# Routing the first feed-forward batch, and loading gate and up weights, inside the state-space stage of a decoder layer

## What was changed

The routing of batch 0 moves into the state-space stage: its scores and ranks go between the steps of the last batch, and its softmax, comparison and masks between the operations of that batch's finish. The transposed input of batch 0 and the routing weights are loaded during the last batch. Gate and up weights are loaded into the buffer that held the attention output projection, once that is used up. Identity, router weight and comparison mask are loaded once, at the start of the state-space stage, and TensorE's first wait there covers them. The feed-forward stage begins with its first products. Its hidden rows and some masks move into buffers of the earlier stages.

```diff
@@ state-space stage, start of SyncE and TensorE
                 sp.dma_start(ctx_t[:, 1], io["ctx_t"][1]).then_inc(ctx_in[1], 16)
                 sp.dma_start(ctx_t[:, 0], io["ctx_t"][2]).then_inc(ctx_in[0], 16)
+                sp.dma_start(w_r[:], io["w_r"]).then_inc(weights, 16)
+                sp.dma_start(before[:], io["before"]).then_inc(weights, 16)
...
-                pe.wait_ge(weights, 64)
+                pe.wait_ge(weights, 16 * 6)
@@ SyncE, last batch and after its rows
+                        if n == 5 and b == B - 1:
+                            sp.wait_ge(projected, (B - 1) * ET)
+                            sp.wait_ge(x2_t_stored, 16)
+                            sp.dma_start(x2_t_0, io["x2_t"][0]).then_inc(soon_in, 16)
+                            sp.dma_start(a_gu, io["a_gu"]).then_inc(soon_in, 16)
...
+                sp.wait_ge(o_sum, B * TT)
+                for at in range(0, FC * P, 3 * P):
+                    cols_of = slice(at, min(at + 3 * P, FC * P))
+                    loaded = io["base_weights"] if at == 0 else io["more_weights"]
+                    sp.dma_start(w_gu[:, :, :, cols_of], io["w_gu"][:, :, :, cols_of]).then_inc(loaded, 16)
                 sp.wait_ge(x2_ready, B)
@@ TensorE
+                def score():
+                    pe.wait_ge(soon_in, 32)
+                    pe.wait_ge(soft_kept, (B - 1) * ET)
+                    for tt in range(TT):
+                        for k in range(DC):
+                            mm = nc.tensor.matmul(p_x[:, 0, tt * E:(tt + 1) * E], x2_t_0[:, k, tt * P:(tt + 1) * P],
+                                                  w_r[:, k], start=(k == 0), stop=(k == DC - 1))
+                    mm.then_inc(scores, 1)
+                def rank(side):
+                    if side == 0:
+                        pe.wait_ge(shifted, 1)
+                    for k in range(DC):
+                        mm = nc.tensor.matmul(p_x[:, side], a_gu[:, side, k], x2_t_0[:, k], ...)
+                    mm.then_inc(rank_sum, 1)
+                def turn_masks():      # 16 transposes of wide into p_y
...
+                        if b == B - 1 and i == SCORE:     # 50
+                            score()
+                        if b == B - 1 and i == RANK_U:    # 54
+                            rank(1)
+                        if b == B - 1 and i == RANK_G:    # 60
+                            rank(0)
...
                 for lt in range(TT):
                     turn_gated(B - 1, lt)
+                turn_masks()
@@ ScalarE, after the walk
+                keep_rank(1)
+                exp_shifted()
+                keep_rank(0)
                 deviation(2 * B - 1)
                 norm_2(B - 1)
                 for k in range(DC):
                     keep_x2_t(B - 1, k)
+                    if k < 2:
+                        keep_share(k)
@@ VectorE
+                        if b == B - 1 and i == SHIFT_S:   # 58
+                            shift_scores()
...
-                for lt in range(TT):
+                for lt, between in enumerate((share_of_sum, compare_shares, rank_shares, widen_masks)):
+                    between()
                     add_gated(B - 1, lt)
                 moments(2 * B - 1, x1)
                 scales(2 * B - 1)
+                choose()
@@ feed-forward stage (batch 0 is routed already)
-                for dst, src in ((w_r, "w_r"), (a_gu, "a_gu"), (ident, "ident"), (before, "before")):
-                    sp.dma_start(dst[:], io[src]).then_inc(first_weights, 16)
-                sp.dma_start(x2_t[:, 0], io["x2_t"][0]).then_inc(x2_t_in, 16)
-                for at in range(0, FC * P, 3 * P):
...
+                for dst, src in ((b_gu, "b_gu"), (a_d, "a_d")):
+                    sp.dma_start(dst[:], io[src]).then_inc(lora_weights, 16)
...
-                pe.wait_ge(first_weights, 16 * 4)
-                score(0)
-                rank(0)
-                turn(0)
...
-                route(0)
-                choose(0)
```

More of the change, by code:

```diff
@@ L1756, in ssm_block_stage @@
         N = ET * DS
-        ident = sb("ident", [P, P])
+        ident, w_r, before = io["ident_sb"], io["w_r_sb"], io["before_sb"]
         eps_col = sb("eps_col", [P, 1])
-        w_in = sb("w_in", [P, 2, DI])
+        ctx_t = io["soon"][:, 0:4 * T].rearrange("p (q k t) -> p q k t", q=2, k=2)
+        w_in = io["soon"][:, 4 * T:].rearrange("p (k d) -> p k d", k=2)
+        x2_t_0 = io["soon"][:, 0:4 * T].rearrange("p (k t) -> p k t", k=DC)
+        a_gu = io["soon"][:, 4 * T:].rearrange("p (s k r) -> p s k r", s=2, k=DC)
         w_x = sb("w_x", [P, ET, DR + 2 * DS])
@@ L1763, in ssm_block_stage @@
         neg_a = sb("neg_a", [P, ET, DS])
-        ctx_t = sb("ctx_t", [P, 2, 2, T])
         tap = sb("tap", [P, ET, T])
@@ L1768, in ssm_block_stage @@
         delta = io["shared"][:, 2:4].rearrange("p b (e t) -> p b e t", e=ET)
-        du = sb("du", [P, 2, ET, T])
+        du = io["pair"][:].rearrange("p (q e t) -> p q e t", q=2, e=ET)
+        chosen = du[:, 0].rearrange("p (s k) t -> p s k t", s=2)
+        wide = du[:, 1].rearrange("p q (t r) -> p q t r", t=TT)
+        share = io["shared"][:, 2, 0:2 * T].rearrange("p (s t) -> p s t", s=2)
+        rank_rows = io["shared"][:, 2, 2 * T:4 * T].rearrange("p (s t) -> p s t", s=2)
+        probs = io["shared"][:, 0, 0:11 * TT * E].rearrange("p (q t e) -> p q t e", q=11, t=TT)
+        compare = io["shared"][:, 0, T:T + 2 * TT * E * E].rearrange("p (q t e) -> p q t e", q=2, t=TT)
         b_rows = sb("b_rows", [P, ROWS, T])
@@ L1774, in ssm_block_stage @@
         y_out = tap
-        w_o = sb("w_o", [P, H, D])
-        o_t = sb("o_t", [P, 2, H, P])
+        w_o = io["big"][:, 0:H * D].rearrange("p (h d) -> p h d", h=H)
+        o_t = io["big"][:, H * D:].rearrange("p (q h t) -> p q h t", q=2, h=H)
+        w_gu = io["big"][:, 0:2 * DC * DFF].rearrange("p (s k c) -> p s k c", s=2, k=DC)
         sums = sb("sums", [P, TT, D])
@@ L1830, in ssm_block_stage @@
         x2_t_stored = sem("x2_t_stored")
+        soon_in = sem("soon_in")
+        scores = sem("scores")
+        shifted = sem("shifted")
+        exped = sem("exped")
+        wide_ready = sem("wide_ready")
+        turned = sem("turned")
+        chosen_ready = sem("chosen_ready")
+        share_ready = sem("share_ready")
+        rank_sum = sem("rank_sum")
+        rank_ready = sem("rank_ready")
+        for name in ("base_weights", "more_weights"):
+            io[name] = io["held"].enter_context(nc.semaphore("k_" + name))
         U, DBL, DT, SOFT_EXP, SOFT_LOG, DU = range(ET, ET + 6)
@@ L1835, in ssm_block_stage @@
         DVE_STEPS = {8 + 6 * et: et for et in range(ET)} | {49: DU}
+        SCORE, RANK_U, SHIFT_S, RANK_G = 50, 54, 58, 60
         O_SPAN, O_STEPS = 13, 9
@@ L1976, in turn_x2 @@
                     mm.then_inc(x2_turned, 1)
+                def score():
[10 more added lines that the diff above has]
+                    for k in range(DC):
+                        mm = nc.tensor.matmul(p_x[:, side], a_gu[:, side, k], x2_t_0[:, k],
+                                              start=(k == 0), stop=(k == DC - 1))
+                    mm.then_inc(rank_sum, 1)
+                def turn_masks():
+                    pe.wait_ge(wide_ready, 1)
+                    pe.wait_ge(y_ready, B * ET)
+                    for q in range(4):
+                        for tt in range(TT):
+                            mm = nc.tensor.transpose(p_y[:, q, tt * P:(tt + 1) * P], wide[:, q, tt], ident[:])
+                    mm.then_inc(turned, 1)
                 def sum_state(j):
@@ L2095, in keep_x2_t, with keep_rank, exp_shifted, keep_share @@
                     nc.scalar.copy(x2_t[:, k], p_turn[:]).then_inc(x2_t_ready, 1)
+                def keep_rank(side):
+                    act.wait_ge(rank_sum, 2 - side)
+                    nc.scalar.copy(rank_rows[:, side], p_x[:, side]).then_inc(rank_ready, 1)
+                def exp_shifted():
+                    act.wait_ge(shifted, 1)
+                    nc.scalar.activation(probs[:, 1], probs[:, 0], ACT.Exp).then_inc(exped, 1)
+                def keep_share(slot):
+                    act.wait_ge(turned, 1)
+                    nc.scalar.copy(share[:, slot], p_y[:, 2 + slot]).then_inc(share_ready, 1)
                 def decay(j):
@@ L2230, in add_gated, with shift_scores @@
                     nc.vector.tensor_tensor(x1[:, lt], x1[:, lt], p_turn[:], ALU.add).then_inc(g_added, 1)
+                def shift_scores():
+                    dve.wait_ge(scores, 1)
+                    s = p_x[:, 0, 0:TT * E].rearrange("p (t e) -> p t e", e=E)
+                    nc.vector.tensor_reduce(probs[:, 2, :, 0], s, AX_X, ALU.max)
+                    dve.drain()
+                    nc.vector.tensor_tensor(probs[:, 0], s, spread(probs[:, 2, :, 0:1], [P, TT, E]),
+                                            ALU.subtract).then_inc(shifted, 1)
@@ new lines, in share_of_sum, with compare_shares @@
+                def share_of_sum():
```

(139 more changed lines are left out.)

## What the kernel has to compute

```python
x = _layernorm(x + attention(x, ...))            # gated delta rule, 16 heads
x = _layernorm(x + state_space(ctx, z=x, ...))   # scan over 512 tokens, 16 states
x = _layernorm(x + feed_forward(x, ...))

def feed_forward(x):                              # DFF=1408, E=8 experts, top K=2, rank R=16
    gate_base, up_base = x @ Wg.T, x @ Wu.T
    base_out = silu(gate_base) * up_base @ Wd.T
    probs = softmax(x @ Wr.T)
    topw, topi = top_k(probs, K)
    expert_w = sum(one_hot(topi, E) * topw[..., None], axis=1)
    for e in range(E):
        h = silu(gate_base + x @ Ag[e].T @ Bg[e].T * 2) * (up_base + x @ Au[e].T @ Bu[e].T * 2)
        acc += (h @ Ad[e].T @ Bd[e].T * 2) * expert_w[:, e]
    return base_out + acc
```

## The kernel as it stood

| what | value |
|---|---|
| median of 3 runs | 4435.1 us |
| the profiled execution's own time | 4440.9 us |
| its span | 4439.1 us |
| TensorE busy | 4124.4 us (93%) |
| VectorE busy | 3216.0 us (72%) |
| ScalarE busy | 2271.0 us (51%) |
| state-space stage | about 2915.6 to 3665.2 us |
| feed-forward stage | from 3665.2 us to the end |
| first gate and up product | at 3692.98 us |
| load of 1,024 KB of attention output, issue to landing | 8.5 us (median of 16) |

### Its profile

The page is one execution under the profiler, slowest core; times in us unless marked ns, Lnnn a source line. Parts: engine busy times, 40 slices in busy tenths (PEclk is TensorE's granted clock), DMA queues, the critical chain, the costliest instruction groups (busy, mean ns, idle before and its releaser), DMA issues. The chain is left out here.

```text
span 4439.1 us, 180073 instructions
## 1 busy us (share of the span) xinstructions
PE 4124.4 (93%) x76786; PEld 2578.2 (58%) x76786; DVE 3216.0 (72%) x5520; ACT 2271.0 (51%) x5547; POOL 882.2 (20%) x1800
## 2 busy tenths in 40 slices
PE   7999999999999999999999999857878768999999
PEld 4676776777777767767677676623333334444443
DVE  4888888888888888888888888569999981222211
ACT  4666666666666666666666666434344331111110
POOL 1323232333323233332323233100000000000000
PEclk9999999999999999999999999878889888999999
DMA  2212221221212212121212212142333223000000
GB/s 74 68 59 64 63 66 60 62 67 56 75 52 71 64 59 73 57 69 59 69 59 66 64 59 68 38 133 68 99 85 96 76 73 142 10 19 29 0 19 10
DMA packets 133579, 277.33 MB, mean 62 GB/s; under 512 B 20860, under 2 KB 62352, under 8 KB 129328
## 3 DMA queue, kind: packets, MB, share of 16 engines
q1 hardware_dynamic: 132640, 265.61, 19.3%
q10 hardware_dynamic: 144, 0.20, 0.0%
HBM read 235.09 MB, written 30.67 MB: 60 GB/s over the span
## 5 line engine op out<-in xcount | busy, mean ns | idle before, releaser
L414 PE MATMUL a_pb<-a_x_t,a_w_qkv 128*128 128x512 f32 x1536 | 835.9, 636 | 17.2 <-DMA a_x_t<-in_x_t 8.7
L1293 DVE TENSOR_TENSOR a_nq<-a_nq,a_tot 128x512 f32<-128x512 f32 (+1 forms) x768 | 492.5, 683 | 121.7 <-PE a_pb L437 81.2
L1255 DVE SCALAR_TENSOR_TENSOR a_acc<-a_pb,a_taps,a_acc 128x511 f32<-128x511 f32 (+2 forms) x576 | 425.2, 738 | 41.9 <-ACT a_acc L848 12.9
L1985 PE MATMUL m_p_y<-m_h,m_ident 128*128 128x512 f32 x512 | 283.7, 706 | 121.5 <-DVE m_h L2183 121.5
L437 PEld LDWEIGHTS a_pb<-a_nq,a_ks 128*32 128x32 f32 x20480 | 212.4, 110 | 172.7 <-issue 145.3
L2451 PE MATMUL f_pb<-f_x_t,f_w_gu 128*128 128x512 f32 x704 | 308.0, 592 | 0.0
L414 PEld LDWEIGHTS a_pb<-a_x_t,a_w_qkv 128*128 128x128 f32 x1536 | 239.0, 190 | 99.8 <-issue 67.8
L2505 ACT ACTIVATE f_gate<-f_pb 128x512 f32<-128x512 f32 x132 | 78.8, 597 | 410.6 <-PE f_pb L2451 274.3
L2177 DVE TENSOR_TENSOR_SCAN m_h<-m_da,m_h 128x2048 f32<-128x2048 f32 x64 | 283.2, 4424 | 6.5 <-ACT m_da L2106 1.0
L1657 POOL COPY a_apt<-a_apt_fine 32x256 f32<-32x256 f32 x256 | 100.5, 393 | 907.8 <-DVE a_apt_fine L1311 882.3
L1985 PEld LDWEIGHTS m_p_y<-m_h,m_ident 128*128 128x128 f32 x512 | 112.3, 227 | 283.9 <-DVE m_h L2183 148.7
(11 more groups left out here) (295 smaller groups left out, 8973.8 us busy)
## 6 DMA issues: line engine op xcount, KB each, us to landing
a_rows<-rows SPq DMA_DIRECT2D x192, 512.0 KB, 3.8
a_amp_sums<-amp_sums SPq DMA_DIRECT2D x64, 508.0 KB, 3.7
attn_o<-a_o_t SPq DMA_DIRECT2D x64, 256.0 KB, 2.5
m_b_rows<-ssm_bc SPq DMA_DIRECT2D x64, 256.0 KB, 3.7
m_c_rows<-ssm_bc SPq DMA_DIRECT2D x64, 256.0 KB, 4.5
m_o_t<-attn_o SPq DMA_DIRECT2D x16, 1024.0 KB, 8.5
a_w_qkv<-in_w_qkv SPq DMA_DIRECT2D x48, 256.0 KB, 2.9
f_w_gu<-in_w_gu SPq DMA_DIRECT2D x3, 1536.0 KB, 18.7
```

The lines of the kernel that those rows point to most:

```text
L414: mm = nc.tensor.matmul(pb[:, V_BANK if i == P_V else KQ_BANK], w_qkv[:, i, k], x_t[:, k, b * T:(b + 1) * T], start=(k == 0), stop=(k == D ...
L1255: last = nc.vector.scalar_tensor_tensor(acc[:, i, d:T], src[:, 0:T - d], taps[:, i, 3 - d:4 - d], acc[:, i, d:T], ALU.mult, ALU.add)
L1293: last = nc.vector.tensor_tensor(part, part, spread(blocks, list(part.shape)), ALU.mult)
L1985: nc.tensor.matmul(p_y[:, et], ident[:], h[:, (b * DS + n) % 3, et], start=(n == 0), stop=(n == DS - 1), skip_group_check=True).then_inc(s ...
```

## Timing with the edit

Faster: a run takes 0.55% less time than it did.

The changed kernel takes 4418.36 us (median of 10 runs, 4409.73 to 4424.63) against 4441.68 us of the kernel before (median of 10 runs, 4428.7 to 4454.73). The ratio is 0.9945, with a 95% interval of 0.993 to 0.996. The gain is 23.3 us by the medians, and the interval allows 18 to 31 us of 4441.68.

A forecast was written before the change was run, and what follows sets the result against it. The prediction took the serial start of the feed-forward stage, 27.8 us before its first product, to set the end where the change acts. 27.8 - 4 - 5 - 3.4 = 15.4 us saved gave 4420 us, range 4408 to 4433 us.

The forecast's parts named there:

- The main cause: Start of the feed-forward stage: the serial loads, scores, ranks and masks before the first gate and up product go, minus 27.8 us.
- the 13.6 us that TensorE was said to wait for loads: Serial start of the feed-forward stage: TensorE waits 13.6 us of the 27.8 us for loads, before batch 0's scores.
- the terms that were to give time back: Three losses set against the 27.8 us: half clock 4 us, state-space stage's first wait 5 us, longer finish 3.4 us.
- The first wait of the state-space stage: TensorE's first wait there covers two more loads behind 1 MB of context; the delay reaches the end, 5 us (3 to 8.5).
- The half clock that moves to the first products: After the barrier: TensorE is still idle before it, so the first products run slow instead of scores and ranks, 4 us.
- The longer finish of the last batch: State-space stage's last batch: ranks delay TensorE's sums 1.5 us, score shift costs 0.7, routing pieces 1.2; 3.4 us in all.
- The way to no gain that was feared: First wait grows 9 us, products lose 6 us, half-clock ranks delay last sums and finish 12 us; about 4435 us.

## Looking back

### Why the prediction came out as it did

The change moves the routing of the first feed-forward batch, and the gate and up loads, from the start of the feed-forward stage into the state-space stage. 4420 us (4408 to 4433) was predicted and 4418.36 us measured, with the ratio to the kernel before at 0.9945 (0.993 to 0.996). The time came out close, the gain did not: 15.4 us were predicted, 23.3 measured (18 to 31). That the two times lie 1.6 us apart is in part luck, as the forecast was counted from 4435.1 us, the median of three runs of the kernel before, and ten runs gave 4441.68.

The main cause is the one that was named: 27.75 us stood between the barrier and the first gate and up product, and 0.05 us are left. Most of it is the routing itself. With the routing put back and all loads still ahead, the first product came 20.15 us after the barrier and the kernel took 4437.74 us, not clear of the kernel before (ratio 0.9995, 0.998 to 1.0011); with the gate and up loads put back instead it came after 6.91 us, at 4426.14 us. One reading of the rows was off without harm to the sum: the 13.6 us that TensorE was said to wait for loads begin before the barrier, and 8.6 us of them lie in the 27.75.

What failed is the size of the terms that were to give time back, and how the last of them comes about. The prediction took 12.4 us for them; from the state-space stage on, the traces show 6.65 us given back and 21.05 us gained.

- **The first wait of the state-space stage, taken as 5 us.** Two small loads, of 16 and 32 KB, were added to it, queued behind 1 MB. It cost 2.56 us at VectorE's first tap, the product of its short convolution that waits for TensorE (46.18 us from the stage's start instead of 43.62), and with those two loads taken out of the wait the stretch was 43.54 us again. The mechanism was right. The size was taken between 3 us and 8.5 us, the whole time from issue to landing of a load of 1,024 KB; the queue was already streaming, at 315 GB/s from the stage's start to the end of that wait, at which 1 MB would take some 3.3 us (an estimate from that rate). The Trainium skill's page "DMA: Bandwidth & Descriptors", section "Queues, rings and completion order", says that each DMA engine takes the descriptors of a ring in order; the trace agrees, as the 32 KB issued last took 8.5 us to land and ended the wait.
- **The half clock that moves to the first products, taken as 4 us.** It cost 2.81 us in the profile of the changed kernel, and 1.76 us with the gate and up loads put back or the first wait made narrow (23.58 and 22.53 us for 48 products, 20.77 us before). That it is the clock was shown by keeping TensorE busy up to the barrier: granted clock 1.00, and 20.84 us. The 4 us were taken from the 5.7 us that scores and ranks lost at the start of the feed-forward stage. That was the wrong yardstick: with the routing put back, the scores (32 records of 8 columns) ran at a granted clock of 0.50 for all of their 6.97 us and the ranks behind them at 0.71, while the 48 products that now come first have 0.88.
- **The longer finish of the last batch, taken as 3.4 us.** It was made up of 1.5 us for ranks that push back the last sums of state rows on TensorE, which VectorE's finish waits for, 0.7 us for the score shift and 1.2 us for the routing pieces. In the profile of the changed kernel it is 1.0 us: 0.37 us from the score shift (two small operations of VectorE ahead of the softmax), 0.64 us from the finish to the last store, and no delay of the last sums. (Another 0.26 us of the table built up in earlier rows, where both kernels do the same.) With the gate and up loads put back, the first wait made narrow, or TensorE kept busy up to the barrier, the last sums took 8.83 instead of 7.13 us and held VectorE up by 1.7 us. With the first wait made narrow the finish itself ran 1.1 us longer than before, which with the 1.7 us and the score shift makes 3.2 us. That is near the forecast, but not for its reason: the ranks ended 1.49 us before the last sums began in the changed kernel's profile and 2.15 us before in the other three, so they push nothing back. What differs is TensorE's clock over the last sums (granted clock 0.81 in those three, 1.00 in the changed kernel's profile); why it was lower in those three executions and not in this one stays open.

The first wait and, in the changed kernel's profile, the finish were each taken 2.4 us too large, the half clock 1.2 us; none changed the sign. The way to no gain that was feared (9 us for the first wait, 6 for the products, 12 for ranks at half clock and the finish) did not come: these took at most 2.9, 2.8 and 3.2 us in the traces with the routing inside the stage, and each of the two rank groups took 3.60 us at a granted clock of 1.00. About 2 us between the 21.05 us of the traces and the 23.3 us of the medians can't be placed: the attention stage, the same in all of these kernels, ended anywhere within 20.6 us, and why stays open.

On the clock, the Trainium skill's page "TensorE: Matmul & The Clock Gate", section "What's actually happening", says that the slow state is the default and recent activity lifts it. The trace agrees at this barrier: a granted clock of 0.66 in the finish with idle gaps, 1.00 in the same finish with the gaps filled.

### What to carry to other kernels

A serial head of a stage can be worth most of its length when it can run inside waits of the stage before: here 27.7 us of loads and routing went, for 6.65 us given back. Split such a head before you move it, as its two halves are not worth the same (20.15 us of routing, 6.91 us of weights). And look at what the moved work adds to a wait at the other end of the earlier stage: two loads of 16 and 32 KB in the first wait cost 2.6 us at VectorE's first tap, and a semaphore of their own gave that stretch back (one trace; a shorter time of the whole kernel was not shown).

### What the runs showed of the hardware

TensorE's clock fell here without idle time of TensorE before it. In the feed-forward stage of the kernel before, the scores of the last batch ran at the upper level, and the 22 records of the down projection right behind them fell to 0.85 in the mean and took 11.24 us, against 9.44 us for the 22 of the next token tile (columns: us, then busy us of TensorE, its weight loads, VectorE, ScalarE and GpSimd, then granted clock, DMA share, GB/s):

```profile
4199.70:4203.33 3.63, 3.63 (x34) 3.63 (x33) 1.98 (x3) 0.00 (x0) 0.00 (x0) 1.00 0.00 0
4203.34:4214.58 11.24, 11.24 (x23) 4.87 (x24) 5.07 (x19) 0.23 (x1) 0.00 (x0) 0.85 0.00 0
4215.44:4224.88 9.44, 9.44 (x23) 4.18 (x23) 0.69 (x1) 0.00 (x0) 0.00 (x0) 1.00 0.00 0
```

What TensorE did before the fall was 3.63 us of score products with 8 columns each, back to back; that these products are the cause is not shown. The fall doesn't come every time: in the kernel with the routing put back, the scores of the second and third batches are 187.27 us apart and those of the third and fourth 185.57 us, with a granted clock of 1.00 in the 11.24 us behind the third batch's scores, where no fall came. So one place in the same code can differ by 1.7 us between executions. The first batch of the state-space stage, from VectorE's first tap to its first norm, took 118.9 us in that kernel and 122.8 us in the kernel before, 3.9 us more; why stays open.
